# Transposing the tiles next to a preparation into the upper two of three joined PSUM banks

### Which function is being tuned?

```python
def edge_scores(h, a_k):
    e = jnp.einsum('bid,bjd->bij', h * a_k[:, 0], h)
    return jax.nn.leaky_relu(e, negative_slope=0.2)

def layer(h, adj, a_0, a_1, a_2, a_3):
    scores = jnp.where(adj == 1, edge_scores(h, a_0), -9e15)
    scores = jnp.where(adj == 2, edge_scores(h, a_1), scores)
    ...
    alpha = softmax(scores, axis=-1)
    return jnp.einsum('bij,bjd->bid', alpha, h)

out = layernorm(x + layer(x, adj, a_0, a_1, a_2, a_3))     # adj holds 0 or 1
```

### What was edited?

The two banks of `ps_trans` and the bank `ps_prep` become one tensor of three banks, in this order. Tiles 2 and 5 of each batch, which are transposed in the pass after a preparation's transposes, go into the upper two banks, and their first four blocks into the third bank, the one of the preparation; the others go into the lower two as before. The waits are given for each half: the first four blocks of an upper tile wait for the preparation's `hT_ready`, the first four of the tile behind it for the `split_rest` of two tiles before, and the last four of every tile for the `split_rest` of the tile before.

```diff
-        ps_trans = ps("ps_trans", [P, T, P])
+        ps_three = ps("ps_three", [P, 3 * BANK])
         ps_out = ps("ps_out", [P, BANK])
-        ps_prep = ps("ps_prep", [P, BANK])
+        ps_trans = ps_three[:, 0:2 * BANK].rearrange("p (t d) -> p t d", t=T)
+        ps_prep = ps_three[:, 2 * BANK:3 * BANK]
...
             if h >= 2:
                 pe.wait_ge(hT_ready, h)
+                pe.wait_ge(lo_ready, T * (b - 1) + 3 * k)
...
+        def in_upper(g):
+            return (g - 1) % T in (1, 4)
+
+        def trans_place(g):
+            return ps_three[:, BANK:3 * BANK] if in_upper(g) else ps_three[:, 0:2 * BANK]
+
+        def column(g, j):
+            c = (j + Q) % T if in_upper(g) else j
+            return slice(c * P, (c + 1) * P)
+
         def transposes(pe, g):
+            b, t = (g - 1) // T, (g - 1) % T
             pe.wait_ge(probs_ready, g + 1)
             if g == 0:
                 pe.wait_ge(hT_ready, 2)
+            elif in_upper(g):
+                if b + 1 < B:
+                    pe.wait_ge(hT_ready, 2 * b + 3 + t // 4)
+            elif g >= 2 and in_upper(g - 1):
+                pe.wait_ge(lo_ready, g - 1)
             else:
                 pe.wait_ge(lo_ready, g)
             for j in range(T):
-                last = pe.transpose(ps_trans[:, j, :], probs[:, g % ROW_SLOTS, j * P:(j + 1) * P], ident[:, :])
+                if j == Q and g >= 1:
+                    pe.wait_ge(lo_ready, g)
+                last = pe.transpose(trans_place(g)[:, column(g, j)], probs[:, g % ROW_SLOTS, j * P:(j + 1) * P], ident[:, :])
             last.then_inc(pT_ready, 1)
...
-            act.activation(pT_hi[:, g % 2, :], ps_trans[:, :, :].rearrange("p t d -> p (t d)"), ACT.Copy,
+            act.activation(pT_hi[:, g % 2, :], trans_place(g), ACT.Copy,
...
-            dve.scalar_tensor_tensor(pT_lo[:, g % 2, :], ps_trans[:, :, :].rearrange("p t d -> p (t d)"), P_SCALE,
+            dve.scalar_tensor_tensor(pT_lo[:, g % 2, :], trans_place(g), P_SCALE,
...
-                pj = slice(j * P, (j + 1) * P)
+                pj = column(g, j)
```

### What did one profiled run look like?

The page is one execution under the profiler, slowest core; times in us unless marked ns, Lnnn a source line. Parts: engine busy times, 40 slices in busy tenths (PEclk is TensorE's granted clock), DMA queues, the critical chain, the costliest instruction groups (busy, mean ns, idle before and its releaser), DMA issues.

```text
span 259.6 us, 6785 instructions
## 1 busy us (share of the span) xinstructions
PE 244.3 (94%) x2519; PEld 188.2 (73%) x2519; DVE 221.6 (85%) x460; ACT 233.8 (90%) x289; POOL 220.7 (85%) x189
## 2 busy tenths in 40 slices
PE   7879999999999999999999999999999999999862
PEld 4347877877787778877877877778778777887651
DVE  0558998989989898998989899899989999898863
ACT  3499988999999999999999999999999999999881
POOL 3558789899898998899899988999998998999712
PEclk9999999999999999999999999999999999999999
DMA  5998436946594956868486756948488645901013
GB/s 126 377 351 326 133 147 180 195 142 220 163 211 158 270 172 169 203 185 256 111 240 185 206 167 201 220 150 247 157 208 201 169 156 151 174 3 39 6 33 92
DMA packets 41554, 46.07 MB, mean 177 GB/s; under 512 B 16944, under 2 KB 33328, under 8 KB 41520
## 3 DMA queue, kind: packets, MB, share of 16 engines
q1 hardware_dynamic: 41520, 45.62, 61.7%
HBM read 37.75 MB, written 4.19 MB: 162 GB/s over the span
## 4 chain that ended last, share of the span: by engine, by line
PE 56%; DVE 17%; ACT 17%; issue 6%; DMA 1%; POOL 0%; POOLq 0%; SPq 0%; ACTq 0%; DVEq 0%
PE ps_edge L434 19%; PE ps_trans L491 18%; DVE pT_lo L506 8%; ACT pT_hi L500 8%; PE ps_out L526 6%; PE ps_out L523 6%; PE ps_out L525 6%; DVE neg_scores L469 3%; ACT probs L479 3%; ACT sloped L457 2%; DVE hT L366 2%; DVE hT L364 2%; ACT hT L354 2%; DMA x_raw<-in_x 1%; DVE y L537 1%
## 5 line engine op out<-in xcount | busy, mean ns | idle before, releaser
L418 POOL TENSOR_TENSOR sloped<-sloped,mask 128x1024 f32<-128x1024 f32 x61 | 130.3, 2135 | 18.3 <-ACT sloped L457 17.1
L506 DVE SCALAR_TENSOR_TENSOR pT_lo<-ps_trans,pT_hi 128x1024 f16<-128x1024 f32 x64 | 78.3, 1223 | 23.9 <-ACT pT_hi L500 22.2
L434 PE MATMUL ps_edge<-hT 128*128 128x512 f16 x384 | 93.3, 379 | 1.7 <-DVE hT L366 1.0
L523 PE MATMUL ps_out<-x_pair,pT_hi 128*128 128x129 f16 x512 | 89.9, 220 | 1.4 <-DVE y L537 1.4
L526 PE MATMUL ps_out<-x_pair,pT_lo 128*128 128x129 f16 x512 | 89.9, 220 | 0.0
L525 PE MATMUL ps_out<-x_pair,pT_hi 128*128 128x128 f16 x512 | 89.8, 219 | 0.0
L469 DVE CUSTOM_DVE_ANT_0 neg_scores<-ps_edge,sloped 128x1024 f32<-128x1024 f32 x64 | 77.7, 1213 | 4.1 <-ACT sloped L457 3.6
L457 ACT ACTIVATE sloped<-ps_edge 128x1024 f32<-128x1024 f32 x64 | 66.1, 1033 | 11.7 <-PE ps_edge L434 6.3
L491 PEld LDWEIGHTS ps_trans<-ident,probs 128*128 128x128 f32 x512 | 56.1, 141 | 25.1 <-ACT probs L479 22.4
L479 ACT ACTIVATE probs<-neg_scores,row_min 128x1024 f32<-128x1024 f32 x64 | 73.9, 1154 | 0.1
L491 PE MATMUL ps_trans<-ident,probs 128*128 128x128 f32 x512 | 67.2, 274 | 5.6 <-DVE pT_lo L506 5.6
(11 more groups left out here) (49 smaller groups left out, 104.9 us busy)
## 6 DMA issues: line engine op xcount, KB each, us to landing
adj_in<-in_adj SPq DMA_DIRECT2D x64, 512.0 KB, 3.8
out<-y_out SPq DMA_DIRECT2D x15, 256.0 KB, 4.3
x_raw<-in_x SPq DMA_DIRECT2D x7, 512.0 KB, 5.1
x_raw<-in_x SPq DMA_DIRECT2D x2, 256.0 KB, 3.1
x_pair<-hT SPq DMA_TRANSPOSE x14, 4.5
out<-y_out SPq DMA_DIRECT2D x1, 192.0 KB, 2.0
a_cols<-in_a SPq DMA_DIRECT2D x4, 0.5 KB, 5.2
out<-y_out SPq DMA_DIRECT2D x1, 64.0 KB, 1.7
```

What stands on the lines that cost most here:

```text
L418: pool.tensor_tensor(sloped[:, g % 2, c:N], sloped[:, g % 2, c:N], mask[:, g % MASK_SLOTS, c:N], ALU.add).then_inc(masked_ready, 1)
L434: last = pe.matmul(z[:, c:c + BANK], hT[:, b % 2, kind, rows], hT[:, b % 2, m, c:c + BANK], start=start, stop=stop)
L506: dve.scalar_tensor_tensor(pT_lo[:, g % 2, :], ps_trans[:, :, :].rearrange("p t d -> p (t d)"), P_SCALE, pT_hi[:, g % 2, :], op0=ALU.mult, ...
L523: pe.matmul(ps_out[:, 0:D + 1], pT_hi[:, g % 2, pj], x_pair[:, b % 2, j, D:2 * D + 1], start=(j == 0), stop=False)
```

### How fast was the old version?

| | before |
|---|---|
| time, median of 3 runs | 261.44 us (261.31 to 261.57) |
| profiled execution, its own time | 261.39 us |
| its span in the trace | 259.6 us |
| TensorE busy, weight load busy | 244.3 us (94%), 188.2 us (73%) |
| ScalarE busy | 233.8 us (90%) |
| VectorE busy | 221.6 us (85%) |
| GpSimd busy | 220.7 us (85%) |
| granted TensorE clock, mean | 0.999 of full speed |

### What did the forecast say?

TensorE was taken to set the pace, ScalarE and VectorE following closely. Removing 14 waits of 0.30 us (4.2 us), limited by ScalarE to about 0.25 us each, gives 3.4 us: 258.0 us, range 256.8 to 260.3.

### Faster or slower?

The edit saved 0.51% of the run time.

| | before | after |
|---|---|---|
| time, median of 21 runs each | 261.45 us | 259.96 us |
| ratio after to before | | 0.9949 (95%: 0.9935 to 0.9962) |
| span of the profiled execution | 259.6 us | 258.2 us |

The kernel is faster by 1.5 us, 0.5%; 258.0 us had been forecast. The direction is the forecast one, and the time lies inside the forecast range of 256.8 to 260.3 us, but the gain is 1.5 us where 3.4 us had been forecast.

What follows compares the result with a forecast made beforehand.

Steps and rivals of the forecast that it cites:

- The wait of the transposes: TensorE, tile after a preparation: transposes wait for split_rest; four starting early in the idle bank remove it at all 14 preparations.
- The size of the wait, 0.30 us: Transposes' wait for split_rest: mean without the longest, (5.6 - 1.1)/15 = 0.30 us; 14 of these are 4.2 us.
- The sum, 3.4 us: Whole kernel: gain over 14 preparations, 4.2 us of waits cut to about 0.25 us each, 3.4 us.
- ScalarE as the limit: ScalarE behind the transposes: lost only 0.18 us there, 4.6 us in all, so limits some gains to about 0.25 us.
- The rival, a cost of the wait amid the transposes: TensorE, every tile: mid-transpose wait breaks pipelining, 0.06 us in 63 tiles, 3.8 us, giving 261.8 us; slower given 0.09.

### Why was the prediction right in direction and too large?

- **The wait of the transposes.** It was said that eight transposes behind each preparation wait for VectorE's `split_rest`, that four of them could run before it into the idle bank, and that the wait would vanish 14 times. That was right: no such wait is left behind a preparation, and the transposes start 0.31 us earlier against the edges before them (0.17 us at the second preparation). With the new banks and waits kept but the early start taken back, the kernel took 261.47 us: the early start is the whole gain.
- **The size of the wait, 0.30 us.** This was close by luck. It was the mean of 15 listed waits, after the longest had been left out as a start-up case. But the longest, 1.15 us, stood at the end of the program, and the mean still held 1.11 us at the end and 0.77 us at the start; the 13 listed behind preparations had 0.20 us each. The start came 0.31 us earlier all the same, because the listed idle time is only a part of the delay: the step from edges to transposes was 1.66 us there and 1.30 us elsewhere.
- **The sum, 3.4 us.** This is the step that failed. Of 0.30 us a preparation the prediction counted 0.25 us as kept (14 times 0.25 is 3.5), let ScalarE alone take the rest, and did not count the wait of the next edges. Kept were 0.48 us at the first two preparations together and about 0.05 us at each of the other twelve. The main cause is a second wait of TensorE that stood just behind the first: the edges may not overwrite `ps_edge` before `merge` has read it, and `merge` did not move. In the kernel before, `row_min`, which ends `merge`, was there at 114.42 and the edges began at 114.61; in the changed kernel the edges follow `row_min` by 0.15 us. So before there were some 0.04 us to spare, and most of the rest became a stop of about 0.24 us at the edges, twelve times, 2.9 us.
- **Why `merge` did not move.** VectorE's 128x4 operation ahead of it (`eps_part` or `variance`) is held until GpSimd's `make_mask`, which makes the mask of a later tile, ends, and takes 0.55 us instead of 0.16. With another operation in its place, which takes one operand from SBUF and is not held (0.17 us), the changed kernel took 256.97 us; the kernel before with the same edit took 261.47 us. The first number shows that this operation is what ate the gain; the second, that it cost nothing as long as the transposes were late. One more operation of 0.21 us on VectorE in these passes of the kernel before changed nothing (261.55 us): it is swallowed by the hold, so VectorE's amount of work was not the limit.
- **ScalarE as the limit.** The prediction gave 0.05 us of each 0.30 us to it. ScalarE did become what releases the transposes: at 13 of 14 preparations they start 0.05 us behind the end of its exponentials, with a step of 1.35 us instead of the 1.30 us seen elsewhere. But that is not what took the gain. ScalarE's wait for the transposes shrank from 4.6 to 1.9 us, 3.1 us of new waiting, for `row_min`, came in its place, and with the held operation replaced ScalarE did not keep the kernel above 257 us.
- **The rival, a cost of the wait amid the transposes.** The change lets TensorE look at a semaphore in the middle of each eight transposes; a cost of 0.06 us a tile, 3.8 us in all, had been named as the strongest way to the other side. It measured at nothing: the eight transposes of a tile with a satisfied wait take about 0.88 us, as before, and 0.93 instead of 0.90 us in the tiles that start early.
- **The end of the program.** Some 0.3 us of the gain came from there, where the first of the two long waits shrank: the tile behind one in the upper banks starts its first four blocks sooner. The prediction did not price this.

The Trainium skill ("SBUF — State Buffer", "SBUF: two separate sides") has the rule for the held operation: the loser of the shared ports blocks until the other engine's instruction ends. The trace agrees: all 28 `eps_part` and `variance` operations of the steady stretch end within 0.03 us of the end of a GpSimd operation. That a replacement of the operation is worth 3 us here is from the runs alone.

### What carries over to other kernels?

Before a wait is priced, look for the next wait of the same engine behind it and read its margin: when its releaser ends against when it is needed. A gain at the first wait is kept only up to that margin, here 0.04 of 0.30 us. Look also at short operations that take several times what the same operation takes elsewhere: their busy time hides a wait, and the engine they end with is the one to look at.

### What did the runs show that had not been expected?

- A VectorE operation on 128x4 elements with two SBUF operands took 0.13 to 0.16 us at the end of the program, without a large GpSimd operation beside it, and up to 0.76 us beside a GpSimd operation of 128x1024, with which it ended to 0.03 us. The profile counts the hold as busy time of VectorE, not as idle time with a releaser, so the list of waits does not have it.
- Moving such an operation takes the hold along: in another pass of the changed kernel `eps_part` took 0.57 us again, and the kernel before became 1.05% slower by the move, as steps of TensorE elsewhere grew from 1.35 to 1.65 us.
- An edit that is worth nothing by itself (261.47 us) is worth 3.0 us on top of a change that is worth 1.5 us.
